# Two graph layers on one core: logits computed on the array's column groups and moved by transfers, the "one plus tanh" taken into the weights, and a last stage that turns its next tile early

## The edit

In the edge stage the logits' matmul swaps its operands: the weights `wLr` (128 x 4) become the loaded side and the 128 edges of a tile the moving side, each of the four tiles in its own 32 columns of the array. The logits come out as rows; ACT copies them and SP moves them by four small transfers a step into `b_logit`, in the place of the turning on PE and ACT's copy at the end of a batch. `1 + tanh` is no longer formed on ACT: row 0 of `sg` stays one, and row 0 of `wUs` holds the sum of the weights. In the last stage the tile loop is written out; PE turns the next tile's x and a in the middle of the quads and multiplies them with `wY` before the output of the tile at hand; the addition that ends the `q110` part goes from DVE to POOL; and the four tables of a later block are summed by adding transfers in the place of DVE.

```diff
+                def move_logits(j):
+
+                    u = j.off % 8
+                    if u == 0:
+                        wait(sp, fin_step, batch_in(j).back(1), 3)
+                        settle(sp, 1)
+                    wait(sp, lg_kept, j, 0)
+                    settle(sp, 1)
+                    for t in range(T):
+                        sp.dma_start(b_logit[T * u + t:128:TB, :], logit_rows[j.b][32 * t:32 * t + H, :]).then_inc(logits_moved.of(j), 16)
...
                         load(n)
                     if k.exists():
                         store(k)
+                    if j.exists():
+                        move_logits(j)
...
+                nc.gpsimd.memset(sg[0:1, :], 1.0).then_inc(places_cleared, 1)
...
-                def scan_tiles(s):
+                def scan_tiles(s, last):
                     wait(dve, spread_kept, s)
+                    wait(dve, logits_moved, last.back(1))
+                    wait(dve, logits_moved, last)
...
+                nc.scalar.activation(wUs[0:1, :], ps[0:1, 7, 0:CS + CV], ACT.Copy).then_inc(weights_kept, 1)
...
-                        keep(b_logit, ps[:, 7, 0:128], spread_kept)
                         keep(b_rank, ps[:, 7, 128:256], spread_kept, -LOW)
                         keep(rank0s[:, bass.ds(s.number(TB, 1), TB)], ps[:, 7, 256:256 + TB], spread_kept)
...
-                        keep(logit[:, :, T * u:T * u + T], ps[:, 2, 0:T * H].rearrange("p (t h) -> p h t", t=T), lg_kept)
+                        wait(act, logits_moved, j.back(2))
+                        keep(logit_rows[j.b], ps[:, 2, 0:Q], lg_kept)
                         keep(ranks_of[:, :, T * u:T * u + T],
                              e_pay[j.off % 4][:, :, RANK_AT].unsqueeze(1).broadcast_to([Q, H, T]), lg_kept)
-                        wait(act, sg_made, j, 0)
-                        nc.scalar.activation(sg[64:128, :], sg[64:128, :], ACT.Copy, bias=1.0).then_inc(sg_made.sem, 1)
...
-                        tr(ps[:, 7, 0:128], logit_all, ident[:, :])
                         tr(ps[:, 7, 128:256], rank_all, ident[:, :])
                         mm(ps[:, 7, 256:256 + TB], first_row[:, :], rank, start=True, stop=True).then_inc(spread.sem, 1)
...
                         wait(pe, xv_kept, j)
+                        settle(pe, 2)
                         for t in range(T):
-                            ins = mm(ps[:, 2, t * H:(t + 1) * H], rl[:, t * Q:(t + 1) * Q], wLr, start=True, stop=True)
+                            ins = mm(ps[32 * t:32 * t + H, 2, 0:Q], wLr, rl[:, t * Q:(t + 1) * Q], start=True, stop=True)
                         ins.then_inc(lg_made.sem, 1)
...
+                mm(ps[0:1, 7, 0:CS + CV], ones_col[64:128, :], wUs[64:128, :], start=True, stop=True).then_inc(weights_added, 1)
...
+                def add_table(c, k):
+                    if k == 1:
+                        pool.wait_ge(sums_begun[c - 1], 16)
+                    else:
+                        pool.wait_ge(sums_added[c - 1], 16 * (k - 1))
+                    rows = aggs[k][0:N, :].rearrange("(p j) c -> p j c", p=P)[:, NJ * c:NJ * c + NJ, :]
+                    nc.gpsimd.dma_start(tab_sum[c % 2], rows, accum_op=ALU.add).then_inc(sums_added[c - 1], 16)
+
+                product(0, 1)
+                product(0, 2)
+                for j in range(NT):
+                    wait(pool, q_started, tile(j))
+                    wait(pool, q_rest, tile(j))
+                    nc.gpsimd.tensor_tensor(q[:, Q0:Q0 + Q1], q[:, Q0:Q0 + Q1], q_part[0], ALU.add).then_inc(q110_made.sem, 1)
+                    halve(j, 0)
+                    halve(j, 1)
+                    if j + 1 < NT:
+                        product(j + 1, 1)
+                    halve(j, 2)
+                    if j + 1 < NT:
+                        product(j + 1, 2)
+                    if j // NJ + 1 < NBLOCK and j % NJ < T - 1:
+                        add_table(j // NJ + 1, j % NJ + 1)
...
-                def take_block(c):
-                    wait(dve, aggs_loaded, c)
-                    agg = tab5[0]
+                def first_block():
...
-                        nc.vector.tensor_tensor(o, agg, tab5[k], ALU.add).then_inc(aggs_added.sem, 1)
...
+                for j in range(NT):
+                    if j % NJ == 0:
+                        wait(dve, cats_made, block_at(j // NJ))
                     q000(j, 0)
-                    if j.back(1).exists():
-                        total(j.back(1), 2)
                     q000(j, 1)
-                    wait(dve, q110_made, j.back(1))
-                    l, r = outer_product(ps[0:P, 6, CS:CS + CV],
-                                         a1x1[:, bass.ds(j.number(1), 1), 0, 0:CV].rearrange("p o c -> p (o c)"))
-                    nc.vector.tensor_tensor(q[:, Q0:Q0 + Q1].rearrange("p (u v) -> p u v", u=CV), l, r,
-                                            ALU.mult).then_inc(q_started.sem, 1)
+                    if j:
+                        total(j - 1, 2)
+                        wait(dve, turned, quad_slot(j - 1, QUADS - 1))
+                    l, r = outer_product(ps[0:P, 6, CS:CS + CV], a1x1[:, j, 0, 0:CV])
+                    nc.vector.tensor_tensor(q[:, Q0:Q0 + Q1].rearrange("p (u v) -> p u v", u=CV), l, r, ALU.mult).then_inc(q_started.sem, 1)
                     terms(j, 0)
                     terms(j, 1)
-                    wait(dve, q_started, j)
-                    wait(dve, q_rest, j)
-                    nc.vector.tensor_tensor(q[:, Q0:Q0 + Q1], q[:, Q0:Q0 + Q1], q_part[0], ALU.add).then_inc(q110_made.sem, 1)
                     total(j, 0)
                     terms(j, 2)
                     total(j, 1)
-
-                tiles(dve, body)
-                total(Group(0, NT - 1, NJ, NT), 2)
-                add_block(Group(0, NBLOCK - 1, 1, NBLOCK))
+                    if j % NJ == 1 and j > NJ:
+                        add_block(j // NJ - 1)
...
-
-                    if j.off % NJ == 0:
-                        wait(act, cats_made, block_of(j))
-                    wait(act, cat_turned, j.back(1))
-                    settle(act, 3)
-                    keep(cat_tile, of(x0a0, j, slice(0, 2 * CS)), tile_taken)
-                    keep(x1_tile, of(x1, j, slice(0, 3 * CV)), tile_taken)
-                    wait(act, cat_turned, j)
-                    wait(act, y_made, j.back(1))
-                    wait(act, tile_made, j.back(1))
-                    keep(catT, ps[:, 7, 0:P], cat_kept)
-                    keep(x1T[0:96, :], ps[0:96, 7, 128:128 + P], cat_kept)
-
...
+                def keep_cat(j):
+                    n = cat_slot(j)
+                    wait(act, turned, n)
+                    wait(act, tile_made, tile(j - 2))
+                    keep(catx[j % 2], ps[:, 4 + n.b, 0:2 * P], kept)
...
+                for j in range(NT):
+                    c = j // NJ + 1
+                    if j % NJ == NJ - 1 and c < NBLOCK:
+                        act.wait_ge(sums_added[c - 1], 16 * (T - 1))
+                        agg, n = tab_sum[c % 2], slice(NJ * c, NJ * c + NJ)
+                        keep(x0a0[:, n, CS:2 * CS], agg[:, :, 0:CS], cats_made)
+                        for k in range(3):
+                            keep(a1x1[:, n, k, 0:CV], agg[:, :, CS + k * CV:CS + (k + 1) * CV], cats_made)
...
+                        if k == EARLY and j + 1 < NT:
+                            keep_cat(j + 1)
+                        if k == QUADS - 1 and j + 1 < NT:
+                            lift(j + 1)
+                        keep_quad(j, k)
...
+                def turn_cat(j):
+                    n = cat_slot(j)
+                    wait(pe, cats_made, block_at(j // NJ))
+                    bank_free(n)
+                    at = j * 3 * CV
+                    nc.tensor.transpose(ps[:, 4 + n.b, 0:P], x0a0[:, j, :], ident[0:P, 0:P])
+                    nc.tensor.transpose(ps[:, 4 + n.b, P:2 * P], x1_all[:, at:at + 128], ident[0:P, 0:P]).then_inc(turned.sem, 1)
...
-                def body(j):
-
-                    wait(pe, tile_kept, j.back(1))
-                    wait(pe, tile_taken, j)
-                    nc.tensor.transpose(ps[:, 7, 0:P], cat_tile, ident[0:P, 0:P]).then_inc(cat_turned.sem, 1)
-                    nc.tensor.transpose(ps[0:96, 7, 128:128 + P], x1_tile, ident[0:P, 0:P]).then_inc(cat_turned.sem, 1)
-                    wait(pe, cat_kept, j)
-                    wait(pe, z_made, j.back(1))
...
+                def bilinear(j):
+                    wait(pe, kept, cat_slot(j))
+                    wait(pe, z_made, tile(j - 1))
                     for k in range(YW // 512):
-                        ins = nc.tensor.matmul(ps[0:P, k, :], catT, wY[:, 512 * k:512 * (k + 1)], start=True, stop=True)
+                        ins = nc.tensor.matmul(ps[0:P, k, :], catx[j % 2][:, 0:P], wY[:, 512 * k:512 * (k + 1)], start=True, stop=True)
                     ins.then_inc(y_made.sem, 1)
-                    turn_quad(j, 0)
+
```

(121 more changed lines are left out.)

149 lines of the change are left out of this document (59 added, 90 removed).

## What the kernel has to compute

```python
# layer 0: attention over the edges of a node (H = 4 heads)
m1_s, m1_v = _cg_tp(msg_s, msg_v, y0, y1, ...)            # weights from rbf @ W_rbf
a = (m1_s @ W_alpha).reshape(e, H, AS_)
a = jnp.where(a > 0, a, 0.2 * a)
a = jnp.sum(a * alpha_dot, axis=-1, keepdims=True)         # the logits, 4 per edge
amax = jax.ops.segment_max(a, dst, num_segments=n)
ex = jnp.exp(a - amax[dst])
alpha = ex / (jax.ops.segment_sum(ex, dst, num_segments=n)[dst] + 1e-16)
val_s = m1_s @ Ws_val
val_v = val_v * jax.nn.sigmoid(val_s @ Wg)[..., None]
val_s = jax.nn.sigmoid(val_s)                              # (1 + tanh(x / 2)) / 2 in the kernel
h = ...                                                    # linear in val_s, val_v
agg = jax.ops.segment_sum(alpha * h, dst, num_segments=n)

# layer 1, last stage: a product of every node's x with its summed messages a
u0 = (einsum('eu,ev,uvw->ew', x0, a0, wu000) + INV_SQRT3 * einsum('euk,evk,uvw->ew', x1, a1, wu110)) / sqrt(fan0)
u1 = (einsum('eu,evk,uvw->ewk', x0, a1, wu011) + einsum('euk,ev,uvw->ewk', x1, a0, wu101)) / sqrt(fan1)
out = node_features + merge(u0 + x0 @ lu0 / 8, u1 + x1 @ lu1 / sqrt(32))
```

## Where the time went without the edit

| what | value |
|---|---|
| measured time, median of 3 | 4139.2 us (4138.79 to 4141.29) |
| the profiled execution: its time, its span | 4133.46 us, 4131.9 us |
| busy over the span: PE, DVE, ACT, POOL | 3416.9, 2932.9, 2105.1, 2322.9 us |
| edge stage, stretch 900 to 2730 us: PE, DVE, ACT busy | 1628.54, 1178.32, 984.39 us of 1830 |
| last stage, stretch 3560 to 4132 us: PE, DVE, ACT, POOL busy | 448.50, 502.77, 197.49, 372.93 us of 572 |
| granted clock of TensorE, edge stretch and last stretch | 0.89, 0.89 of full speed |

### Its profile

How to read it: one execution, slowest core, us unless ns; L and a number is a source line. 1 busy time by engine, 2 the same in 40 slices (tenths; PEclk the granted TensorE clock), 3 DMA queues, 4 the chain that set the end, 5 groups by cost and what they waited for, 6 DMA issues and landing times. The chain is left out here.

```text
span 4131.9 us, 81822 instructions
## 1 busy us (share of the span) xinstructions
PE 3416.9 (83%) x17800; PEld 2164.5 (52%) x17800; DVE 2932.9 (71%) x7684; ACT 2105.1 (51%) x7981; POOL 2322.9 (56%) x1939
## 2 busy tenths in 40 slices
PE   4788884999999999999999996458787877488888
PEld 3566662455555555555555553236555555355555
DVE  7666663667666667666666674249888888599998
ACT  4444442565555556556555653136666666433333
POOL 3677775443444344434443440448888888676676
PEclk9999999999999989999999996579999999799999
DMA  2222222122222222222222220159999999400000
GB/s 58 51 57 57 57 57 53 46 63 55 57 67 57 56 61 62 57 57 63 61 59 56 66 59 29 34 132 218 201 199 201 193 202 200 78 17 16 23 4 9
DMA packets 415820, 324.90 MB, mean 79 GB/s; under 512 B 189299, under 2 KB 340109, under 8 KB 415410
## 3 DMA queue, kind: packets, MB, share of 16 engines
q1 hardware_dynamic: 294015, 204.82, 17.9%
q0 software_dynamic: 121520, 117.34, 16.4%
HBM read 215.66 MB, written 106.25 MB: 78 GB/s over the span
## 5 line engine op out<-in xcount | busy, mean ns | idle before, releaser
L1095 POOL DMA_INDIRECT room<-src_rows,room x416 | 394.5, 948 | 877.7 <-DMA room<-in_order 612.0
L1315 ACT ACTIVATE room<-ps 128x164 f32<-128x164 f32 (+7 forms) x1105 | 423.0, 409 | 721.6 <-PE ps L1521 375.3
L1941 POOL DMA_INDIRECT aggs<-room x416 | 651.9, 1567 | 161.4 <-issue 78.1
L1149 DVE TENSOR_TENSOR room<-ps,room 128x512 f32<-128x512 f32 x520 | 329.0, 682 | 373.1 <-PE ps L1432 372.7
L597 POOL DMA_INDIRECT in_order<-room x416 | 410.4, 986 | 220.6 <-issue 124.4
L1138 DVE SCALAR_TENSOR_TENSOR room<-ps,room 128x128 f32<-128x128 f32 (+1 forms) x1664 | 447.0, 334 | 90.7 <-PE ps L1449 65.7
L1095 POOL DMA_INDIRECT room<-dst_rows,room x416 | 394.8, 949 | 140.5 <-issue 140.5
L1449 PE MATMUL ps<-room 96*128 96x480 f32 x832 | 384.7, 585 | 2.7 <-DVE room L1138 1.4
L1363 ACT ACTIVATE room<-ps,room 128x32 f32<-128x32 f32 (+1 forms) x1664 | 330.3, 315 | 39.9 <-PE ps L1440 35.3
L2349 ACT ACTIVATE room<-ps 128x500 f32<-128x500 f32 (+1 forms) x350 | 169.9, 499 | 345.0 <-PE ps L2411 283.5
L2054 PE MATMUL ps<-room 128*128 128x352 f32 x832 | 325.5, 474 | 0.0
(11 more groups left out here) (326 smaller groups left out, 7352.8 us busy)
## 6 DMA issues: line engine op xcount, KB each, us to landing
room<-proj_rows SPq DMA_DIRECT2D x416, 272.0 KB
sums<-room SPq DMA_DIRECT2D x416, 82.0 KB
room<-in_order SPq DMA_DIRECT2D x208, 52.0 KB, 2.0
aggs<-room SPq DMA_DIRECT2D x108, 78.1 KB
room<-aggs SPq DMA_DIRECT2D x20, 390.6 KB
proj_rows<-room SPq DMA_DIRECT2D x27, 265.6 KB
in_order<-room POOLq DMA_INDIRECT x416, 2.2
room<-src_rows,room POOLq DMA_INDIRECT x416
```

The costliest lines, as they stand in the source:

```text
L1095: nc.gpsimd.indirect_dma_start(to[b][:, t * D:(t + 1) * D], None, table, bass.IndirectOffsetOnAxis(ap=e_pay[q][:, t, c:c + 1].bitcast(I32) ...
L1149: nc.vector.tensor_tensor(by_tile(prod[k]), ps[:, at:at + 2, 256 * half:256 * half + 256].rearrange("p b (i e) -> p b i e", i=2), by_tile( ...
L1315: nc.scalar.activation(out_, in_, ACT.Copy, scale=scale).then_inc(ev.sem, 1)
L1941: nc.gpsimd.indirect_dma_start(aggs[t], bass.IndirectOffsetOnAxis(ap=m_first[k.off % 4][:, t:t + 1], axis=0), m_msg[b][:, t, :], None, com ...
```

## A guess before measuring

The prediction took PE to set the pace of the edge stage and DVE that of the last stage. Its sum was 4139 - 35 (edge stage) - 70 (last stage) = 4034 us, range 3980 to 4095.

## Measured

Change in run time: -3.6%.

The changed kernel takes 3990.8 us (median of three, 3990.34 to 3993.02) against 4139.2 us: the ratio is 0.9642, with a 95% interval of 0.962 to 0.9663, and the difference 148 us. The two profiled spans, 4131.9 and 3991.3 us, differ by 140.6 us. Between marks that both traces have, the span splits as follows.

A forecast was written before the change was run, and what follows sets the result against it.

The forecast's parts named there:

- 35 us were forecast for the edge stage: Edge stage: 50 us from the logits' matmuls and 10 us around "one plus" gained, 25 us lost to the moves.
- 70 us were forecast for the last stage: Last stage: 502 instead of 572 us, with three engines near 445 and about 57 us for start, tail and imperfect overlap.
- PE scarcely waited for one plus: Edge stage: dropping ACT's 62.1 us for "one plus" gains 10 us, for rows kept earlier and logits no longer turned.
- Four narrow logits' matmuls at 0.66 us, 0.48 us saved a step: Edge stage: four logits' matmuls take 0.66 instead of 1.13 us a step, 50 us over 104 steps on PE's path.
- The moves cost 2 us a batch: Edge stage: moves queue behind four row stores; half the delay shows, about 2 us in each of 13 batches, 25 us.
- Last stage, DVE's load to 441 us and the stage to 502: Last stage: DVE loses 35.5 us of addition and four fifths of 32.6 us of tables, 502.8 to 441; stage 502 us.
- POOL and PE were forecast at 441 and 449 us: Last stage: POOL takes 25 additions at 2.71 us, 372.9 to 441; PE stays at 449, less savings in handovers.
- The rival named in the prediction: Edge stage: SP's queue holds each step 2 us longer, 208 us over 104 steps, time 4277 us; slower given 0.06.

## Review

### Why the prediction was right on the time and wrong in its parts

**The measured outcome.** 148 us went, where 105 us were forecast, 4034 us with a range of 3980 to 4095. The direction held, and the range by 11 us. By stages, 35 us were forecast for the edge stage and 60 went; 70 us were forecast for the last stage and 91 went.

The two largest causes are waits in an engine's order. In the edge stage an operation of ACT (the one that formed `1 + tanh`) stood ahead of a copy that PE needed. With that operation alone put back into the changed kernel it took 4048 us, 57 us more, and the edge stage was back within 4 us of its time before. In the last stage PE had to wait until the output of a tile was copied out and ACT had then copied the next tile into fixed staging tiles. The tile loop, from the first to the last product with `wY`, took 515 us before and 425 us after. With PE's strict order and DVE's work put back it took 463 us without that staging and 503 us with it: 40.6 us. Relief of DVE and early turning together gave 38 us (463 to 425), and some 10 us stay open.

**"PE scarcely waited for one plus": wrong.** The prediction counted about 10 us for the operation's 62 us of ACT together with side effects. The line that it went by shows only that ACT stood idle for 2.4 us ahead of the operation, not what PE waited for. PE's matmul that reads the operation's result did wait for only 0.9 us in 99 steps, but the wait stood elsewhere: after the operation ACT evicts the sum of rows that PE must see copied before its next row sum. Ahead of the row sums PE waited 56.4 us for ACT's copies in the kernel before and 21.2 us in the changed one. From the start of the logits to that row sum it was 2.57 us before and 1.37 us after, and of the 1.2 us by which an ordinary step got shorter (15.9 to 14.7 us) 0.8 us came back with the operation. In a step PE showed only 0.47 us idle there, since it turned other tiles in between.

**Four narrow logits' matmuls at 0.66 us, 0.48 us saved a step: too small.** They took 0.42 us instead of 1.13, so 0.71 us saved. The mechanism was right. The price was borrowed from four matmuls of the last stage with 64 loaded columns. With the logits as before and ACT's operation still gone the ordinary step took 15.3 us against 14.7: 0.6 us of the 0.71 showed.

**The moves cost 2 us a batch: too small.** The mechanism was right: the four transfers that bring the logits to their place went out behind four row stores. DVE's wait ahead of the scan rose from 47.2 to 138.1 us in 13 batches, 7.0 us each, and the step that closes a batch from 24.5 to 29.0 us. The prediction took the 3.8 us from the scan's old start to the end of the stores and let half of them show, without a reason. The moves' own time had no term: 3.5 us from the first one's issue to the scan (1486.17 to 1489.66 us). The 3.8 and the 3.5 us together come close to the 7.0. With the moves issued ahead of the stores the kernel took 3918 us, 72 us less than the changed one. The moves as they stand eat more than the narrow matmuls give: with the logits computed and turned as before, and nothing else undone, the kernel took 3968 us, 23 us less than the changed kernel. That the gain of the edge stage, 60 us against 35, missed by no more is luck: ACT's operation, counted at 10 us with its side effects, was worth 57, and the moves, counted at 25 us, lost 72 by their place in SP's order alone.

**Last stage, DVE's load to 441 us and the stage to 502: the load right, the stage too long.** In the window that answers to the one forecast, DVE was busy for 435 us, PE for 413, POOL for 404, and the window took 482 us. POOL and PE were forecast at 441 and 449 us; some 27 us of what PE lost are the products with `wY`, whose 200 matmuls fell from 752 to 617 ns each on average (see below). The prediction spoke of handovers and gave them no price, which is the term that it lacked. With DVE's work put back (the addition and the table sums) the tile loop took 459 us instead of 425, at 456 us of DVE busy: DVE did set the pace, and its relief was worth 34 us of the 90 with the early turning, and 20 us without it (463 to 443 us). Turning early alone was worth 18 us with a relieved DVE (443 to 425 us) and 3.6 us with a loaded one (463 to 459 us); that last difference is hardly above the 2 us by which four kernels with the same last stage differ, and the whole time did not show it. A written-out loop alone changed nothing that can be told (0.9988, 0.9975 to 1.0001).

**Why the staging cost so much.** After the output's matmul PE waited for ACT's copy out, its two copies in and one more eviction: 2.1 us from the start of the last output matmul to the `wY` product (3801.8 to 3803.9 us) in the run with the staging, 1.0 us (3801.3 to 3802.3) in the run that differs only by its absence. The products themselves were slower too: their busy time was 124.8 us instead of 94.6, so most of the 40.6 us can lie there. The windows view of two products with `wY`, one of the kernel before and one of the changed kernel (busy time of PE, weight loads, DVE, ACT, POOL; granted clock; DMA):

```profile
3807.00:3812.20 5.20, 5.19 (x8) 2.14 (x9) 1.98 (x2) 0.00 (x0) 2.49 (x2) 0.67 0.00 0
```

```profile
3771.70:3775.20 3.50, 3.50 (x9) 1.57 (x10) 3.50 (x2) 0.28 (x1) 3.42 (x3) 1.00 0.00 0
```

In the kernel before, the granted clock was 0.67 on average over one such product, a part of it at the lower of the two levels (1.2 and 2.4 GHz), 0.54 in another of 6.6 us, and 1.00 in a third of 3.69 us. In the changed kernel the product shown, with PE at work up to it, ran at 1.00 throughout. The mean of these matmuls went from 752 to 617 ns, and between the two runs that differ by the staging alone it was 619 ns without and 782 ns with it.

All tiles but the first can be counted by PE's idle time between the tile's last multiplication with `wQ` and the next product with `wY`:

| kernel | PE idle ahead of the product | products of 5.0 to 6.7 us | products of 3.7 us |
|---|---|---|---|
| before | 1.75 to 2.35 us | 12 | 12 |
| before, loop written out | 1.75 us | 17 | 7 |
| strict order, DVE's work and staging put back | 1.73 to 1.91 us | 19 | 5 |
| the same without the staging | 0.84 or 0.85 us | 0 | 24 |
| strict order alone put back, 4 tiles | 1.85 us | 3 | 1 |
| strict order alone put back, the 20 others | 0.84 or 0.85 us | 0 | 20 |
| changed | 0 | 0 | 24 |

The long products ran at a mean granted clock of 0.55 to 0.73, the short ones at 1.00. So where PE stood idle for 1.7 us or more ahead of it, a product ran at the lower level for part of its time in 51 of 76 cases, and in none of the 68 others. That the wait brought the lower clock is read from this count, the fifth and sixth row within one run; why it did so in two cases of three and not in all stays open.

**The rival named in the prediction**, that SP's queue would hold every step by 2 us and the kernel take 4277 us, did not come: ordinary steps got shorter, and only the step that closes a batch waited for the moves.

**From a move's issue to its use.** The Trainium skill, page "DMA: Bandwidth & Descriptors", section "Anatomy of one DMA — SWDGE (gpsimd) path", gives a fixed cost of about 2 us for a transfer that GpSimd issues. The moves here are issued by SP: the last of the four went out in the half microsecond before 1488.41 us and DVE began at 1489.66 us, 1.8 us after that issue began, which is of the same size, and 1.7 to 2.6 us in all 13 batches; the 9.7 us between the start of the logits and the moves' issue are another matter, SP's order.

### What to carry to other kernels

Before an operation is called free because its consumer does not wait, look at what stands behind it in its engine's order, and who waits for that. A small transfer that feeds the next step must go out ahead of stores that wait for one another. A staging copy that starts only after the last output is copied costs PE's wait, and here most products behind that wait ran at a lower clock as well; price such handovers by the distance between the two matmuls on either side.

### What the runs showed of the hardware

The same addition of two 125 x 800 tables on DVE took 2.58 us (median) in the kernel before and 0.99 us in the changed kernel with DVE's work put back. The order on POOL differs between the two. In the kernel before, the twelve additions in the tile loop all ran beside POOL's operations and took 2.24 to 2.59 us, and the three ahead of it, where POOL had not begun, took 0.99 us. In the run with DVE's work put back, three additions of the loop ran beside POOL and took 2.59 to 3.01 us, and the nine others found POOL idle and took 0.97 to 0.99 us. The Trainium skill, page "SBUF — State Buffer", section "SBUF: two separate sides", says that DVE and GpSimd share one pair of ports, taken by one instruction at a time. The two traces fit that, within each run; no run was made to change only the overlap.
